# Moving the small scalings of the layer norms to GpSimd, re-timing the ternary sign and the transposes, and starting five loads of W at once

## What was changed

- The two layer norms of rows now share `scaling`: VectorE makes the statistics and the negated mean, and GpSimd both the power and the product of negated mean and reciprocal deviation, which VectorE made before, after waiting for the power.
- At the start, x's second tile has its own buffer `xs` (and `xn3` as output), so that all five buffers take pieces of W at once; casts of W are emitted ahead of row statistics.
- In the pass that writes signs, ScalarE's sign is emitted in the slot of its piece, and VectorE's half comes after the scan of the same slot; the slots of the pass change.
- The last transposes of a block's upper rows move one slot later, as do nearly all parts of `Back`; the first load of x of a block is emitted at the end of the block before.

```diff
--- before.py
+++ after.py
@@ -233,6 +233,11 @@
         hTr = sb(ra, "hTr", [P, NHT, CHA], F32)
         ra.close()
 
+        rs = contextlib.ExitStack()
+        sb(rs, "gap5", [P, 146 * 1024], FP8)
+        xs = sb(rs, "xs", [P, C], F32)
+        rs.close()
+
         rf = contextlib.ExitStack()
         xn1T0 = sb(rf, "xn1T0", [P, KC, CHF], BF16)
         zb = [sb(rf, f"zb{i}", [P, CHF], F32) for i in range(NZ)]
@@ -307,32 +312,39 @@
         xn1T_mark = {q: [] for q in range(NF)}
         xn1T_free = [None, None]
         free = {"xin": None, "xn": None, "nm1": None, "rs1": None, "rs2": None,
-                "xn3": None, "nm3": None, "rs3": None, "xr": None, "rs4": None, "sc4": None, "bs4": None}
+                "xn3": None, "nm3": None, "mv1": None, "mv3": None, "xr": None, "rs4": None, "sc4": None, "bs4": None}
+
+        def scaling(n, st, src, t_in):
+
+            mv, ve, rs, nm = sm[f"mv{n}"], s1[f"ve{n}"], s1[f"rs{n}"], s1[f"nm{n}"]
+            for j in range(4):
+                t = DVE.do(op.bn_stats(st[:, 6 * j:6 * j + 6], src[:, 512 * j:512 * j + 512]), t_in)
+            t = DVE.do(op.bn_aggr(mv, st[:, :]), t, free[f"mv{n}"])
+            DVE.do(op.tensor_scalar(out=ve, in0=mv[:, 1:2], scalar1=EPS, scalar2=None, op0=ALU.add), t)
+            t = DVE.do(op.tensor_scalar(out=mv[:, 0:1], in0=mv[:, 0:1], scalar1=-1.0, scalar2=None, op0=ALU.mult), t)
+            t = POOL.do(op.tensor_tensor(out=rs, in0=ve, in1=mhalf[:, :], op=ALU.pow), t, t_half, free[f"nm{n}"])
+            t = POOL.do(op.tensor_tensor(out=nm, in0=mv[:, 0:1], in1=rs, op=ALU.mult), t)
+            free[f"mv{n}"] = t
+            return t
 
         def ln_stats(src, t_in):
-            for j in range(4):
-                t = DVE.do(op.bn_stats(st1[:, 6 * j:6 * j + 6], src[:, 512 * j:512 * j + 512]), t_in)
-            t = DVE.do(op.bn_aggr(sm["mv1"][:, :], st1[:, :]), t, free["nm1"])
-            t = DVE.do(op.tensor_scalar(out=s1["ve1"][:, :], in0=sm["mv1"][:, 1:2], scalar1=EPS,
-                                        scalar2=None, op0=ALU.add), t)
-            return POOL.do(op.tensor_tensor(out=s1["rs1"][:, :], in0=s1["ve1"][:, :], in1=mhalf[:, :],
-                                            op=ALU.pow), t, t_half, free["rs1"])
-
-        def ln_norm(src, t_rs):
-            t = DVE.do(op.scalar_tensor_tensor(
-                out=s1["nm1"][:, :], in0=sm["mv1"][:, 0:1], scalar=-1.0, in1=s1["rs1"][:, :],
-                op0=ALU.mult, op1=ALU.mult), t_rs, free["rs1"])
-            t = ACT.do(op.activation(out=xn[:, :], in_=src[:, :], func=AF.Identity,
-                                     bias=s1["nm1"][:, :], scale=s1["rs1"][:, :]), t, free["xn"])
-            free["nm1"] = free["rs1"] = t
+            return scaling(1, st1, src, t_in)
+
+        def ln_norm(src, t, out=None):
+            free["nm1"] = t = ACT.do(op.activation(
+                out=(xn if out is None else out)[:, :], in_=src[:, :], func=AF.Identity,
+                bias=s1["nm1"], scale=s1["rs1"]), t, free["xn"] if out is None else None)
             return t
 
-        def ln_transpose(n, t):
+        def ln_transpose(n, t, src=None):
             k, tt = divmod(n, TA)
-            t = SP.dma(d_tr[k % 2], op.dma_start(out=xnT[k % 2][:, :, tt * P:(tt + 1) * P], in_=xn[:, :],
-                                                 transpose=True), t, xnT_free[k % 2])
-            free["xn"] = t
+            t = SP.dma(d_tr[k % 2] if src is None else d_xb[1], op.dma_start(
+                out=xnT[k % 2][:, :, tt * P:(tt + 1) * P], in_=(xn if src is None else src)[:, :], transpose=True),
+                t, xnT_free[k % 2])
+            if src is None:
+                free["xn"] = t
             xnT_mark[k].append(t)
+            return t
 
         def ln_load(n):
             return SP.dma(d_xin, op.dma_start(out=xin[:, :], in_=x_d[n]), free["xin"])
@@ -391,48 +403,34 @@
                                                     accum_out=acc[:, n:n + 1]), t, acc_free[0])
                 yield
 
-        def tern_pass(srcs, thr, nthr, dst, marks, share):
-
+        def tern_pass(srcs, thr, dst, marks):
 
 
             phase[0] = "tern"
             ahead = []
 
             def lower(n, i, t):
-                k = n % 3
-                if share:
-                    t = ACT.do(op.activation(out=qst[k][:, :], in_=stage[i], func=AF.Sign, scale=1.0 - 2.0 ** -24,
-                                             bias=thr, saturate=False), t, q_free[k])
-                return t
+                return ACT.do(op.activation(out=qst[n % 3][:, :], in_=stage[i], func=AF.Sign, scale=1.0 - 2.0 ** -24,
+                                            bias=thr, saturate=False), t, q_free[n % 3])
 
             def store(n, t):
                 q_free[n % 3] = marks[n] = SP.dma(d_q[n % 3], op.dma_start(out=dst(n), in_=qst[n % 3][:, :]), t)
 
-            low = done = None
+            done = None
             for n in range(len(srcs)):
-                if done is not None:
-                    store(n - 1, done)
                 while len(ahead) < min(3, len(srcs) - n):
                     ahead.append(slab_load(srcs[n + len(ahead)]))
                 i, t = ahead.pop(0)
                 k = n % 3
-                if share and low is not None:
-                    t = DVE.do(op.scalar_tensor_tensor(
-                        out=qst[k][:, :], in0=stage[i], scalar=thr, in1=qst[k][:, :],
-                        op0=ALU.is_gt, op1=ALU.min, saturate=False), low)
-                else:
-                    t = DVE.do(op.tensor_scalar(
-                        out=qst[k][:, :], in0=stage[i], scalar1=nthr, scalar2=-1.0,
-                        op0=ALU.is_lt, op1=ALU.mult, saturate=False), t, q_free[k])
-                    t = DVE.do(op.scalar_tensor_tensor(
-                        out=qst[k][:, :], in0=stage[i], scalar=thr, in1=qst[k][:, :],
-                        op0=ALU.is_gt, op1=ALU.add, saturate=False), t)
-                slab_free[i] = done = t
+                t = lower(n, i, t)
+                if done is not None:
+                    store(n - 1, done)
                 half[0] = True
                 yield
                 half[0] = False
-                if ahead:
-                    low = lower(n + 1, *ahead[0])
+                slab_free[i] = done = DVE.do(op.scalar_tensor_tensor(
+                    out=qst[k][:, :], in0=stage[i], scalar=thr, in1=qst[k][:, :],
+                    op0=ALU.is_gt, op1=ALU.min, saturate=False), t)
                 yield
             store(len(srcs) - 1, done)
 
@@ -464,8 +462,8 @@
             fcs = [wfc_d[ht, k] for ht in range(HT) for k in range(2)]
             yield from abs_pass(fcs)
             yield from mean_abs(80, "am_fc", "thr_fc", "nthr_fc")
-            yield from tern_pass(fcs, amc["thr_fc"][:, :], amc["nthr_fc"][:, :],
-                                 lambda n: qfc_d[n // 2][:, (n % 2) * 1024:(n % 2 + 1) * 1024], qfc_mark, True)
+            yield from tern_pass(fcs, amc["thr_fc"][:, :],
+                                 lambda n: qfc_d[n // 2][:, (n % 2) * 1024:(n % 2 + 1) * 1024], qfc_mark)
 
         q7_free = [[], []]
         q7_done = []
@@ -659,22 +657,14 @@
                 x1_mark[row] = POOL.dma(d_st[buf is xr2], op.dma_start(out=x1_d[row], in_=buf[:, :]), t)
 
             def s3(self, tt):
-                for j in range(4):
-                    t = DVE.do(op.bn_stats(st2[:, 6 * j:6 * j + 6], self.buf[tt][:, 512 * j:512 * j + 512]), self.t[tt])
-                t = DVE.do(op.bn_aggr(sm["mv3"][:, :], st2[:, :]), t, free["nm3"])
-                t = DVE.do(op.tensor_scalar(out=s1["ve3"][:, :], in0=sm["mv3"][:, 1:2], scalar1=EPS,
-                                            scalar2=None, op0=ALU.add), t)
-                self.t[tt] = POOL.do(op.tensor_tensor(out=s1["rs3"][:, :], in0=s1["ve3"][:, :], in1=mhalf[:, :],
-                                                      op=ALU.pow), t, t_half, free["rs3"])
+                self.t[tt] = scaling(3, st2, self.buf[tt], self.t[tt])
 
             def n3(self, tt):
                 row, buf = self.k * TA + tt, self.buf[tt]
-                t = DVE.do(op.scalar_tensor_tensor(
-                    out=s1["nm3"][:, :], in0=sm["mv3"][:, 0:1], scalar=-1.0, in1=s1["rs3"][:, :],
-                    op0=ALU.mult, op1=ALU.mult), self.t[tt], free["rs3"])
                 t = ACT.do(op.activation(out=xn3[:, :], in_=buf[:, :], func=AF.Identity,
-                                         bias=s1["nm3"][:, :], scale=s1["rs3"][:, :]), t, free["xn3"])
-                free["nm3"] = free["rs3"] = t
+                                         bias=s1["nm3"][:, :], scale=s1["rs3"][:, :]),
+                           self.t[tt], free["xn3"])
+                free["nm3"] = t
                 free["xn3"] = xh_mark[row] = POOL.dma(d_xh, op.dma_start(out=xh_d[row], in_=xn3[:, :]), t)
                 if buf is xr2:
                     slab_free[0] = slab_free[1] = [x1_mark[row], t]
@@ -1055,20 +1045,24 @@
 
 
```

(35 more changed lines are left out.)

## What the kernel has to compute

```python
def attn(x, W, b):                       # a linear recurrence along the sequence
    params = einsum('btc,dc->btd', x, W) + b
    gates, values = split(params, 2, axis=-1)
    # h_t = sigmoid(gate_t) * h_{t-1} + tanh(value_t)
    return associative_scan(_scan_op, (sigmoid(gates), tanh(values)), axis=1)

def ffn(x, w_fc, w_proj):                # ternarize: -m, 0 or m, m = mean|w|, threshold 0.7 m
    h = square(relu(einsum('bsd,hd->bsh', x, ternarize(w_fc))))
    return einsum('bsh,dh->bsd', h, ternarize(w_proj))

x = x + layernorm(attn(layernorm(x), W, b))              # x: 16 x 2048 x 2048, W: 4096 x 2048
x = x + layernorm(ffn(layernorm(x), w_fc, w_proj))       # hidden 5120
```

## Where the time went without the edit

| what | us |
|---|---|
| time, median of 3 runs | 3162.07 (3160.26 to 3166.31) |
| the profiled execution's own time | 3165.74 |
| its span in the profile, slowest core | 3164.2 (cores 3122.0 to 3164.2) |
| TensorE matmul busy | 2999.3 (95%) |
| VectorE busy | 1713.7 (54%) |
| ScalarE busy | 1345.8 (43%) |
| GpSimd busy | 303.9 (10%) |

### Its profile

The page is one execution under the profiler, slowest core; times in us unless marked ns, Lnnn a source line. Parts: engine busy times, 40 slices in busy tenths (PEclk is TensorE's granted clock), DMA queues, the critical chain, the costliest instruction groups (busy, mean ns, idle before and its releaser), DMA issues.

```text
span 3164.2 us, 53790 instructions; the slowest of 8 cores (3122.0 to 3164.2 us)
## 1 busy us (share of the span) xinstructions
PE 2999.3 (95%) x20660; PEld 2046.6 (65%) x20660; DVE 1713.7 (54%) x2472; ACT 1345.8 (43%) x2118; POOL 303.9 (10%) x454
## 2 busy tenths in 40 slices
PE   3899898999899999999999999999999999999997
PEld 2788787888788864868678676685444444444443
DVE  2355445667666638523567676741554454454454
ACT  2435555444444456667566666653111111111111
POOL 0011111111111111111011111110000000000000
PEclk8999999999999999999999999999999999999999
DMA  7968787777776879365565746618333233333231
GB/s 227 306 203 249 232 267 223 222 225 224 229 243 204 239 256 271 119 191 142 155 163 161 189 145 181 182 40 303 132 130 107 103 122 122 103 122 114 97 126 68
DMA packets 303806, 564.59 MB, mean 178 GB/s; under 512 B 150080, under 2 KB 196288, under 8 KB 289472
## 3 DMA queue, kind: packets, MB, share of 16 engines
q1 hardware_dynamic: 267680, 401.74, 43.0%
q0 software_dynamic: 35872, 159.40, 14.4%
HBM read 372.85 MB, written 154.66 MB: 167 GB/s over the span
## 4 chain that ended last, share of the span: by engine, by line
PE 71%; DMA 8%; DVE 7%; SPq 6%; issue 4%; ACT 4%; POOL 0%; DVEq 0%; ACTq 0%; POOLq 0%
PE psA L112 44%; PE psB L112 27%; SPq L108 6%; DMA slab<-wfc 5%; DVE st L100 2%; DVE xr L120 1%; ACT xn L92 1%; PE psB L144 1%; DMA slab<-wpj 1%; DMA xr<-x 1%; DVE qst L120 1%; DMA xnT<-xn 1%; DMA slab<-W 1%; DVE hTr L140 1%; DVE q L136 1%
## 5 line engine op out<-in xcount | busy, mean ns | idle before, releaser
L112 PE MATMUL psA<-xnT,wt 128*128 128x256 bf16 x8192 | 947.3, 279 | 69.1 <-DMA xnT<-xn 38.9
L112 PEld LDWEIGHTS psA<-xnT,wt 128*128 128x128 bf16 x8192 | 818.6, 100 | 182.1 <-issue 72.3
L112 PE MATMUL psA<-xn1T,wq 128*128 128x512 bf16 (+1 forms) x2560 | 436.7, 329 | 1.7 <-ACT zb L92 1.4
L140 DVE TENSOR_TENSOR_SCAN hTr<-gt,hTr 128x256 f32<-128x256 f32 x248 | 183.4, 742 | 337.6 <-ACT hTr L92 337.2
L112 PEld LDWEIGHTS psA<-xn1T,wq 128*128 128x128 fp8e4 x2560 | 250.6, 98 | 174.2 <-issue 2.4
L112 PE MATMUL psB<-w,hs 128*128 128x512 fp8e4 x1600 | 349.9, 379 | 0.0
L112 PE MATMUL psA<-w,hs 128*128 128x512 fp8e4 x1600 | 349.9, 379 | 0.0
L112 PEld LDWEIGHTS psB<-w,hs 128*128 128x128 bf16 x1600 | 156.6, 98 | 188.8
L112 PEld LDWEIGHTS psA<-w,hs 128*128 128x128 bf16 x1600 | 156.5, 98 | 188.8
L112 PE MATMUL psB<-xn1T,wq 128*128 128x256 bf16 (+1 forms) x1776 | 275.3, 313 | 2.8 <-DVE xn1T L136 2.8
L112 PEld LDWEIGHTS psB<-xn1T,wq 128*128 128x128 fp8e4 x1776 | 174.9, 99 | 91.8 <-issue 6.6
(11 more groups left out here) (82 smaller groups left out, 3417.1 us busy)
## 6 DMA issues: line engine op xcount, KB each, us to landing
slab<-wfc SPq DMA_DIRECT2D x160, 512.0 KB, 6.6
slab<-wpj SPq DMA_DIRECT2D x160, 512.0 KB, 4.7
pc<-h_s SPq DMA_DIRECT2D x64, 640.0 KB, 5.8
h_s<-hst_b POOLq DMA_DIRECT2D x140, 256.0 KB, 3.1
xr<-x POOLq DMA_DIRECT2D x32, 1024.0 KB, 9.5
x_s<-xr POOLq DMA_DIRECT2D x32, 1024.0 KB, 7.0
xb<-x_s SPq DMA_DIRECT2D x64, 512.0 KB, 4.7
xin<-x SPq DMA_DIRECT2D x31, 1024.0 KB, 7.6
```

The costliest lines, as they stand in the source:

```text
L112: return lambda e: e.matmul(*a, **k)
L140: return lambda e: e.tensor_tensor_scan(*a, **k)
```

## Forecast, written ahead of the run

TensorE was taken to bound the kernel, busy 2999 of 3164 us. From 3162 us, minus 10 (start), minus 25 (late scans), plus 3 (update of x) gave 3130 us, range 3100 to 3156.

## Measured

Change in run time: -1.2%.

| | before | after |
|---|---|---|
| time, us | 3161.2 (median) | 3124.17 and 3125.24 |
| ratio, 95% interval | | 0.988 (0.9838 to 0.9921) |
| profiled execution, us; its slowest span | 3165.74; 3164.2 | 3124.17; 3122.7 |
| spans of the cores | 3122.0 to 3164.2 | 3068.5 to 3122.7 |
| TensorE matmul busy, slowest core | 2999.3 | 2976.5 |

In some runs, of either kernel, the cores of one die ran at a lower granted clock and took longer; times and ratios here leave those runs out. The kernel is 1.2% faster, about 37 us. Nearly all of it lies in the first stage: on the slowest cores its last matmul starts at 1131.6 before and 1091.1 after, 40.5 us earlier, and the span is 41.5 us shorter.

A forecast was written before the change was run, and what follows sets the result against it.

The forecast's parts named there:

- the slots as the largest term: First stage, gates and scans: transposes one slot (3.6 us) later cover most waits for late scans, 25 of 47.9 us off.
- why the scalings help: First stage: negated mean on GpSimd, VectorE no longer waiting for the power, helps scans; no size of its own, within 25 us.
- the start, 10 us: Kernel start: five pieces of W load at once, casts not behind row statistics; about 10 us less, nearly all waits for W.
- the cost at the update, 3 us: First stage, update of x: one slot less before the next transposes, charged as 3 us more.
- the 15.35 us: First stage, before the update of x: VectorE was said to have once waited 15.35 us for a load of x.
- TensorE's 165 us of idle time: Whole kernel: TensorE busy 2999 of 3164 us, so the change can only take from its idle 165 us.

## Review

### Why the prediction was right, and where its reasons were not

The forecast was 3130 us in a range of 3100 to 3156, faster with a chance of 0.84; measured were 3124 us, ratio 0.988 (0.9838 to 0.9921). The total was right, but partly by luck: the main part of the gain had another cause than the one that the sum named.

The change has four parts, which were also run apart: the *scalings* (the product of negated mean and reciprocal deviation made by GpSimd), the *sign pass* (new order and slots of the pass that writes the signs of w_fc), the *slots* (the last transposes and the norm-and-update work behind them one slot later) and the *start* (five loads of W at once). Beside the casts of W at the start, TensorE waits mainly in three places of the first stage: at a transpose for the scan that it transposes ("for scans"), at the next transposes for VectorE's update of x, which must first read the old ones ("for the update"), and at the matmuls for rows that a transfer transposes ("for transposed tiles"). Waits are means of the eight cores of one execution.

**The main cause** is that the small product ahead of each row normalisation left VectorE's queue, so that ScalarE no longer stood for it; it pays only together with a second part. Before, ScalarE stood 171 us for that product (200 to 1060 us), because it lies in VectorE's queue behind 2.3 us updates and behind scans, and sigmoid and tanh stood behind it. In the traces each wait of TensorE for a scan can be followed back through the queues of VectorE and ScalarE to the first idle time of more than 0.15 us that was not a wait for ScalarE's tanh: before, 31 of the 37 us end at ScalarE's wait for this product, and with the scalings moved alone 1 of the 15 us that are left. With all parts but the scalings ScalarE's wait was 151 us and the kernel took 3183 us, slower than before (3158 to 3169 us on the same chip); TensorE waited 70 us for the update, and 45 of them end at the product. With the scalings and the new order of the sign pass, and nothing of the rest, the ratio was 0.9856 (0.9817 to 0.9895), the whole gain. With the scalings, the slots and the new start it was 0.9839.

How long ScalarE stands is no measure by itself: with the slots alone it stood 91 us for the product, with scalings and sign pass 79 us for GpSimd, and the ratios were 0.9965 and 0.9856. What counts is which of these waits reach TensorE. Two things stay open. The product was only moved to another engine; whether it would do as well on VectorE, emitted ahead of the update, was not tried. And scalings with slots ran only together with the start.

**No part does it alone.** The scalings alone gave 0.996, the slots alone 0.9965, the sign pass alone 0.9989. The three together would be 0.9914 if they simply multiplied; scalings and sign pass alone reached 0.9856. With the scalings alone TensorE's waits for scans fell from 37 to 15 us, but its waits for transposed tiles rose from 2 to 40: ScalarE stood 145 us before signs whose pieces of w_fc had not landed. With the new order of the pass added, that was 8 us, and the waits for transposed tiles 13. That ScalarE's stand and the crowd of transfers feed each other is what the timeline suggests, one stretch of it; which comes first was not tried apart.

**Step that failed: the slots as the largest term.** The prediction took 25 of 47.9 us off mainly by moving each late transpose one slot (3.6 us) back, and named the scalings as a help beside it. The mechanism was real, since with the slots moved alone the waits for scans went from 37 us to zero, but 24 us more of waits for the update and 10 us more for transposed tiles came instead, and 0.35% was left. Of the 39 us for the update, 15 still end at ScalarE's wait for the product and 21 at VectorE's wait for GpSimd's power in the norm ahead of the update. In the full change the slots are not needed: with them put back the ratio was 0.982 (0.978 to 0.986). The late scans were a symptom of ScalarE's queue, and the prediction did not read ScalarE's waits up the chain.

**Step that was half wrong: why the scalings help.** It said that VectorE no longer waits for GpSimd's power. VectorE hardly did before (at most 1.0 us on a core in 200 to 1060 us). It was ScalarE that waited, for VectorE. After the change VectorE even waits more for a power, 6.6 us, in the norm ahead of the update, whose product stayed on VectorE, and 13.5 of the 17 us that TensorE still waits for the update end there.

**Step that was over-sized: the start, 10 us.** TensorE's waits in the first 200 us fell by 4.6 us: 2.1 at the first transposed tile, 2.8 at the casts that VectorE makes. At the end of the first stage nothing of it could be seen: two kernels that differ by the start alone ended it at 1062 and 1063 us, on different chips, and their ratios (0.9856 and 0.982) have overlapping intervals.

**Step that was right in the sum alone: the cost at the update, 3 us.** In the full change the wait for the update and the product behind it is 17 us against 14 before, so the net was right, but with the slots alone it was 39, and with start, slots and sign pass without the scalings 70. One reading behind the term was wrong: the 15.35 us are the load of x from issue to landing, and VectorE waited under 1 us for such loads on any core before (9.9 us after). A term missing from the sum is the wait for transposed tiles, which rose by 13 us.

**What was missing altogether: the clock.** The prediction said that the change can only take from TensorE's 165 us of idle time. But the first stage ends 45 us earlier on the mean core, and 12 us of that is not idle time: the same 8192 matmuls are busy 938.6 us before and 926.3 after, and the mean granted clock of the dies went from 0.984 to 0.988 and 0.989. With the scalings alone, 32 matmuls took 5.41 us right after a wait of 9.33 us, in a stretch of 10 us with a mean granted clock of 0.67 of full (2.4 GHz), and 3.66 us in the same timeline where TensorE had run on; 10 us later the granted clock was 1.00. So this wait was paid for a second time, in part at the lower of the two levels (1.2 GHz). The Trainium skill, page "TensorE: Matmul & The Clock Gate", section "Part 1: The HAM clock gate", says that the throttled clock is the default and that activity releases it; in this stretch the trace agrees. The sum of the waits does not set this cost alone: with only the slots moved it fell from 56 to 52 us (200 to 1140 us), and the matmuls were busy 928.7 us all the same. Which waits cost clock was not tried.

So the sum, 35 - 3 = 32 us against 37 measured, was near in total and wrong in its parts: one term too large (start, 10 for 5), one too small and given to the wrong part (late scans: 25 forecast, while all 37 went, by the scalings with a second part and not by the slots alone), two left out with opposite signs (clock, 12 us gained; transposed tiles, 13 us lost).

### What to carry to other kernels

When a bottleneck engine waits for a result that comes late, follow the waits of the engines behind it until one is found that stands for a tiny operation in another engine's queue; here a 0.15 us product cost ScalarE 171 us and sat three steps ahead of TensorE's wait. Moving the consumer later hides such a wait but takes slack from the next consumer; taking the tiny operation out of the busy queue removed it here. Judge the parts of a change together as well as singly: here three parts gave 0.1 to 0.4% each alone, the kernels that had the one that mattered and at least one of the other two gave 1.2 to 1.8%, and the one that had the other two without it took 3183 us, against 3158 to 3169 with none.

### What the runs showed of the hardware

- The transfer that transposes 128x2048 bf16 took 10.3 to 11.2 us from issue to landing (medians of the eight cores before, 540 to 1060 us; 15.2 at most), and 9.0 to 17.7 us, 24.7 at most, with the scalings alone. In one such stretch the transfer engines were busy to 1.09 to 1.25 while moving 128 to 163 GB/s; at 324 GB/s the share was 0.96. A packet is counted whole where it starts, so the share can pass 1. In 710 to 730 us of that stretch 2039 of 2385 packets were under 512 B: a full transfer share is no measure of bytes.
- A power on 128x1 numbers took GpSimd 0.88 us in the median and a product of two such columns 0.19 us (0.63 at most), while VectorE does the latter in 0.15: the move costs at most half a microsecond a time.
